# Group sums, means and magnitudes a piece further ahead, and another order of first loads and row sums, in a macaron layer on one core

**Profiler page.** The page is one execution under the profiler, slowest core; times in us unless marked ns, Lnnn a source line. Parts: engine busy times, 40 slices in busy tenths (PEclk is TensorE's granted clock), DMA queues, the critical chain, the costliest instruction groups (busy, mean ns, idle before and its releaser), DMA issues.

```text
span 964.9 us, 11459 instructions
## 1 busy us (share of the span) xinstructions
PE 882.9 (92%) x4175; PEld 419.2 (43%) x4240; DVE 479.4 (50%) x978; ACT 390.4 (40%) x738; POOL 58.1 (6%) x86
## 2 busy tenths in 40 slices
PE   0587999793999899999999999999999999999998
PEld 0433444341444334445545454644444444444443
DVE  5685777872342335554537373645334444333332
ACT  4665777551553235531211112225334443334331
POOL 1010000010000000000000000000001000000000
PEclk9898999897899989999999999999999999999999
DMA  9953552499244466764205050504434334532325
GB/s 245 222 136 85 131 131 55 86 202 171 66 110 88 88 142 142 152 110 88 55 3 86 1 88 1 88 12 82 88 72 66 66 66 89 96 78 55 55 55 131
DMA packets 257720, 91.20 MB, mean 95 GB/s; under 512 B 244224, under 2 KB 244224, under 8 KB 257664
## 3 DMA queue, kind: packets, MB, share of 16 engines
q1 hardware_dynamic: 257664, 90.47, 45.8%
HBM read 25.43 MB, written 4.19 MB: 31 GB/s over the span
## 4 chain that ended last, share of the span: by engine, by line
PE 83%; DMA 5%; DVE 4%; ACT 3%; issue 2%; SPq 1%; POOL 1%; ACTq 0%; DVEq 0%; POOLq 0%
PE gate_ps L969 22%; PE up_ps L969 20%; PE proj_ps L981 20%; PE up_ps L1055 6%; PE gate_ps L1055 6%; PE proj_ps L991 4%; DVE slots L708 1%; PE proj_ps L1066 1%; DMA slots<-slots 1%; DMA att_w<-in_L_ffn_w_gate_up_dram 1%; ACT att_w L536 1%; PE sum_ps L957 1%; DMA aw_raw<-in_L_ffn_w_gate_up_dram 1%; ACT slots L521 1%; ACT att_w L543 1%
## 5 line engine op out<-in xcount | busy, mean ns | idle before, releaser
L969 PE MATMUL gate_ps<-gu_w,xT 128*128 128x512 bf16 (+1 forms) x924 | 218.1, 378 | 32.0 <-ACT silu L500 21.7
L969 PE MATMUL up_ps<-gu_w,xT 128*128 128x512 bf16 (+1 forms) x927 | 215.0, 374 | 0.9
L981 PE MATMUL proj_ps<-down_w,slots 128*128 128x512 bf16 x941 | 209.9, 379 | 1.9 <-DMA slots<-slots 0.9
L695 DVE SCALAR_TENSOR_TENSOR slots<-up_ps,silu 128x512 f32<-128x512 f32 x128 | 88.5, 691 | 211.9 <-PE up_ps L969 181.6
L500 ACT ACTIVATE silu<-gate_ps 128x512 f32<-128x512 f32 x128 | 75.8, 592 | 210.8 <-PE gate_ps L969 210.8
L969 PEld LDWEIGHTS gate_ps<-gu_w,xT 128*128 128x128 f16 x944 | 92.5, 101 | 140.8 <-ACT silu L500 22.7
L981 PEld LDWEIGHTS proj_ps<-down_w,slots 128*128 128x128 f16 x960 | 93.8, 98 | 114.0 <-issue 1.4
L969 PEld LDWEIGHTS up_ps<-gu_w,xT 128*128 128x128 f16 x944 | 92.6, 101 | 105.8 <-issue 3.3
L510 ACT ACTIVATE o_buf<-slots 128x512 f32<-128x512 f32 x128 | 80.4, 628 | 98.7 <-DVE slots L695 98.5
L708 DVE SCALAR_TENSOR_TENSOR slots<-slots,inv 128x512 f16<-128x512 f32 x124 | 90.9, 744 | 8.5 <-ACT slots L521 8.5
L521 ACT ACTIVATE slots<-slots,inv 128x512 f16<-128x512 f32 x124 | 86.3, 711 | 19.1 <-POOL inv L459 19.1
(11 more groups left out here) (87 smaller groups left out, 708.5 us busy)
## 6 DMA issues: line engine op xcount, KB each, us to landing
aw_raw<-in_L_attn_w_qkv_dram SPq DMA_DIRECT2D x24, 256.0 KB, 2.9
aw_raw<-in_L_ffn_w_gate_up_dram SPq DMA_DIRECT2D x8, 512.0 KB, 4.3
att_w<-in_L_ffn_w_gate_up_dram SPq DMA_DIRECT2D x8, 512.0 KB, 4.2
out_dram<-xs SPq DMA_DIRECT2D x16, 256.0 KB, 2.6
xs<-in_L_attn_x_dram SPq DMA_DIRECT2D x3, 1024.0 KB, 7.1
aw_raw<-in_L_ffn_w_proj_dram SPq DMA_DIRECT2D x4, 512.0 KB, 3.9
att_w<-in_L_ffn_w_proj_dram SPq DMA_DIRECT2D x4, 512.0 KB, 3.8
aw_raw<-in_L_attn_w_proj_dram SPq DMA_DIRECT2D x8, 256.0 KB, 3.4
```

What stands on the lines that cost most here:

```text
L695: nc.vector.scalar_tensor_tensor(out=h_rows(i, q), in0=up_ps[:, j % 2, :], scalar=GU_OUT, in1=silu[:, j % 2, :], op0=ALU.mult, op1=ALU.mul ...
L969: mm = nc.tensor.matmul(ps[:, j % 2, first:first + width], xT(m)[:, t, r, k, :], gu_w[:, k, c:c + width], start=(k + r == 0), stop=(k == D ...
L981: mm = nc.tensor.matmul(proj_ps[:, use % 2, :], h_turned(i)[:, r, j, :], down_w[:, j, :], start=(r + j == 0), stop=(r == 1 and j == HC - 1))
```

**Old kernel.**

| what | value |
|---|---|
| time, median of 3 | 966.92 us (966.88 to 969.55) |
| profiled execution: its time; its span | 966.64 us; 964.9 us |
| TensorE matmul busy | 882.9 us, 92% of the span |
| VectorE, ScalarE, GpSimd busy | 50%, 40%, 6% |
| mean granted TensorE clock | 0.975 |
| DMA | 91.20 MB, mean 95 GB/s |
| chain that ended last | TensorE 83%, DMA 5%, VectorE 4%, ScalarE 3% |

**Reference program.**

```python
def ternary_quant(w_fp32, g=64):
    w = w_fp32.astype(bfloat16)
    w_g = w.reshape(-1, g)
    scale = clip(mean(abs(w_g), axis=-1, keepdims=True), 1e-08, None)
    q = clip(round(w_g / scale), -1, 1)
    return w + ((q * scale).reshape(w.shape) - w)

def ffn(x, w_gate_up, w_proj):                 # x (4,512,512), H = 2048
    gate, up = split(x @ ternary_quant(w_gate_up).T, 2, axis=-1)
    return rms_norm(silu(gate) * up) @ ternary_quant(w_proj).T

x = x + 0.5 * ffn(layernorm(x), w_gate_up, w_proj)
x = x + attention(layernorm(x), w_qkv, w_proj_attention, b_proj)
x = x + 0.5 * ffn(layernorm(x), w_gate_up, w_proj)
```

**Modification.** Group sums, means and magnitudes are formed one piece earlier against the rest of a piece's work, with one buffer more each for turned weights, magnitudes and scales; the cast to bf16 runs five pieces ahead in place of four. All four first tiles of x are loaded before piece 1; the turns of block 0's x are spread over two pieces, and the loads of blocks 1 and 2 and the turns of block 1's x come later in SyncE's queue. Units 0 and 1 of the attention weights are loaded before the first turn of h; the 16 row sums are spread over tiles 8 to 10 (6, 6 and 4), and their maximum is taken one tile earlier.

```diff
+def units_summed(i, q=None):
+    first, count = {8: (0, 6), 9: (6, 6), 10: (12, 4)}.get(i, (0, 0))
+    cuts = [first + count * k // QH for k in range(QH + 1)]
+    return range(cuts[0], cuts[QH]) if q is None else range(cuts[q], cuts[q + 1])
+
+def units_cut(i):
+    return range(4 * (i - 12), 4 * (i - 12) + 4) if 12 <= i < LAYER else range(0)
...
-        w_turn = [region(1024 * i, BF16) for i in range(4)]
-        w_twice = [region(4096 + 1024 * i, BF16) for i in range(3)]
-        w_scale = [region(7168 + 1024 * i, BF16) for i in range(2)]
-        w_hat = region(9216, BF16)
+        w_turn = [region(c, BF16) for c in (0, 1024, 2048, 3072, 14336)]
+        w_twice = [region(4096 + 1024 * i, BF16) for i in range(4)]
+        w_scale = [region(8192 + 1024 * i, BF16) for i in range(3)]
+        w_hat = region(11264, BF16)
...
 # SyncE
             def turn_piece(p):
                 sp.wait_ge(wb_done, p + 1)
-                if p >= 4:
-                    sp.wait_ge(wq_done, p - 3)
+                if p >= 5:
+                    sp.wait_ge(wq_done, p - 4)
...
             load_piece(0)
-            for t in range(2):
+            for t in range(TILES):
                 sp.dma_start(x_tile(0, t), x_v[0][:, t]).then_inc(x0_here[t], 16)
             load_piece(1)
-            for t in range(2, TILES):
-                sp.dma_start(x_tile(0, t), x_v[0][:, t]).then_inc(x0_here[t], 16)
             for p in range(PIECES):
                 turn_piece(p)
                 if p + 2 < PIECES:
                     load_piece(p + 2)
-                if p == 1:
+                if p in (1, 2):
+                    turn_x(0, 2 * p - 2)
+                    turn_x(0, 2 * p - 1)
+                if p == 3:
                     load_x(1)
-                    for t in range(TILES):
-                        turn_x(0, t)
-                if p == 4:
+                if p == 13:
                     load_x(2)
-                if 7 <= p < 7 + TILES:
-                    turn_x(1, p - 7)
+                if 9 <= p < 9 + TILES:
+                    turn_x(1, p - 9)
+            load_unit(0)
+            load_unit(1)
             turn_h(0)
...
             for i in range(EARLY, LAYER):
-                for u in range(4 * (i - EARLY), 4 * (i - EARLY) + 4):
-                    if u < UNITS:
-                        if u >= 2:
-                            sp.wait_ge(abs_done, u - 1)
+                for u in units_summed(i):
+                    if u >= 2:
+                        sp.wait_ge(abs_done, u - 1)
                         load_unit(u)
-                    else:
-                        w = u - UNITS
-                        if w == 0:
-                            sp.wait_ge(abs_done, UNITS)
-                            load_unit(0)
-                            load_unit(1)
-                        turn_unit(w)
-                        if w + 2 < UNITS:
-                            load_unit(w + 2)
+                for u in units_cut(i):
+                    if u == 0:
+                        sp.wait_ge(abs_done, UNITS)
+                        load_unit(0)
+                        load_unit(1)
+                    turn_unit(u)
+                    if u + 2 < UNITS:
+                        load_unit(u + 2)
                 if i > EARLY:
                     turn_h(i - 1)
                 turn_x(i // TILES + 1, i % TILES)
...
 # GpSimd
-                if i == 12:
+                if i == 11:
                     pool.wait_ge(gmax_done, 1)
                     nc.gpsimd.partition_all_reduce(gall[:, :], gmax[:, :], P, bass.bass_isa.ReduceOp.max)\
...
 # ScalarE
             to_bf16(0)
+            x_high(0, 0)
             to_bf16(1)
-            x_high(0, 0)
             twice_size(0)
             x_high(0, 1)
+            x_high(0, 2)
             group_means(0)
             to_bf16(2)
             twice_size(1)
-            x_high(0, 2)
             x_high(0, 3)
+            group_means(1)
             to_bf16(3)
+            twice_size(2)
+            to_bf16(4)
             for p in range(PIECES):
                 js = [divmod(j, EARLY) for j in step_pairs(p)]
                 if js:
                     silu_gate(js[0][1], js[0][0])
-                group_means(p + 1)
-                twice_size(p + 2)
+                group_means(p + 2)
+                twice_size(p + 3)
...
-                to_bf16(p + 4)
+                to_bf16(p + 5)
...
-                    if EARLY <= i < 12:
-                        row_sum(4 * (i - EARLY) + q)
+                    for u in units_summed(i, q):
+                        row_sum(u)
...
 # VectorE
-                if i == 11:
+                if i == 10:
                     largest_row_sums()
...
 # TensorE
             group_sums(0)
-            for t in range(2):
-                pe.wait_ge(xT_here[t], 16)
+            group_sums(1)
             for p in range(4):
-                group_sums(p + 1)
+                group_sums(p + 2)
                 pe.wait_ge(wq_done, p + 1)
                 for i in range(2):
+                    if p == 0:
+                        pe.wait_ge(xT_here[i], 16)
                     gate_up(i, 0, P * p, P)
             for p in range(4, PIECES):
-                group_sums(p + 1)
+                group_sums(p + 2)
```

More of the change, by code:

```diff
@@ L215, in region @@
             return att_w[:, first:first + 1024].bitcast(dt)
-        w_raw = (aw_raw[:, :, :].rearrange("p s d -> p (s d)"), att_w[:, 10240:12288].bitcast(F32))
+        w_raw = (aw_raw[:, :, :].rearrange("p s d -> p (s d)"), att_w[:, 12288:14336].bitcast(F32))
         w_row = (aw_hl[:, :, :].rearrange("p r n -> p (r n)").bitcast(BF16), bias[:, :].bitcast(BF16))
-        w_turn = [region(1024 * i, BF16) for i in range(4)]
-        w_twice = [region(4096 + 1024 * i, BF16) for i in range(3)]
-        w_scale = [region(7168 + 1024 * i, BF16) for i in range(2)]
-        w_hat = region(9216, BF16)
+        w_turn = [region(c, BF16) for c in (0, 1024, 2048, 3072, 14336)]
+        w_twice = [region(4096 + 1024 * i, BF16) for i in range(4)]
+        w_scale = [region(8192 + 1024 * i, BF16) for i in range(3)]
+        w_hat = region(11264, BF16)
         gate_ps = pb("gate_ps", [P, 2, 512], F32)
@@ L232, in macaron_kernel @@
         raw_here = [sem(f"raw_here{i}") for i in range(2)]
-        wt_here = [sem(f"wt_here{i}") for i in range(4)]
+        wt_here = [sem(f"wt_here{i}") for i in range(5)]
         xT_here = [sem(f"xT_here{t}") for t in range(TILES)]
@@ L321, in turn_piece @@
                 sp.wait_ge(wb_done, p + 1)
-                if p >= 4:
-                    sp.wait_ge(wq_done, p - 3)
-                sp.dma_start_transpose(w_turn[p % 4].rearrange("p (a m) -> p a m", a=8), w_row[p % 2])\
-                  .then_inc(wt_here[p % 4], 16)
+                if p >= 5:
+                    sp.wait_ge(wq_done, p - 4)
+                sp.dma_start_transpose(w_turn[p % 5].rearrange("p (a m) -> p a m", a=8), w_row[p % 2])\
+                  .then_inc(wt_here[p % 5], 16)
             def turn_x(m, t):
@@ L527, in to_bf16 @@
                     if p >= 2:
-                        act.wait_ge(wt_here[(p - 2) % 4], 16 * ((p - 2) // 4 + 1))
+                        act.wait_ge(wt_here[(p - 2) % 5], 16 * ((p - 2) // 5 + 1))
                     nc.scalar.activation(w_row[p % 2], w_raw[p % 2], ACT.Copy).then_inc(wb_done, 1)
@@ L532, in twice_size @@
                 if p < PIECES:
[L533 to L536, removed]
+                    act.wait_ge(wt_here[p % 5], 16 * (p // 5 + 1))
+                    if p >= 4:
+                        act.wait_ge(what_done, p - 3)
+                    nc.scalar.activation(w_twice[p % 4], w_turn[p % 5], ACT.Abs, scale=2.0).then_inc(w2_done, 1)
             def group_means(p):
@@ L540, in group_means @@
                     act.wait_ge(sums_done, p + 1)
-                    if p >= 2:
-                        act.wait_ge(size_done, p - 1)
-                    nc.scalar.activation(w_scale[p % 2], sum_ps[:, :], ACT.Copy, scale=1.0 / 128).then_inc(s_done, 1)
+                    if p >= 3:
+                        act.wait_ge(size_done, p - 2)
+                    nc.scalar.activation(w_scale[p % 3], sum_ps[:, :], ACT.Copy, scale=1.0 / 128).then_inc(s_done, 1)
             to_bf16(0)
+            x_high(0, 0)
             to_bf16(1)
-            x_high(0, 0)
             twice_size(0)
             x_high(0, 1)
+            x_high(0, 2)
             group_means(0)
@@ L731, in least_scale @@
                     dve.wait_ge(s_done, p + 1)
-                    nc.vector.tensor_scalar(w_scale[p % 2], w_scale[p % 2], 1e-8, None, ALU.max).then_inc(clip_done, 1)
+                    nc.vector.tensor_scalar(w_scale[p % 3], w_scale[p % 3], 1e-8, None, ALU.max).then_inc(clip_done, 1)
             def over_half(p):
                 dve.wait_ge(clip_done, p + 1)
-                nc.vector.tensor_tensor(w_twice[p % 3], w_twice[p % 3], w_scale[p % 2], ALU.is_gt).then_inc(over_done, 1)
```

(13 more changed lines are left out.)

**Predicted.** TensorE, busy 92% of the span, was taken to set the end, so the gain is its removed waits: 13.8 + 5.1 + 3 + 7 + 5 - 2 = 31.9 us, cut to 30. Forecast: 937 us, range 926 to 952.

**After the run.** Change in run time: -1.3%.

The changed kernel takes 954.4 us (median; 952.8 to 954.7) against 966.9 us before: a ratio of 0.9866, with a 95% interval of 0.9839 to 0.9893. It is faster by 12.5 us (1.3%, and the two kernels' runs don't overlap) in place of the 30 us forecast, and lies above the range. The profiled execution took 954.0 us, with a span of 952.2 us and a mean granted clock of 0.982.

What follows compares the result with a forecast made beforehand.

Steps and rivals of the forecast that it cites:

- the weights' stage: Stage before the first projection: 7 us from waits for magnitudes, 5 from the start, 2 lost to later turns of x.
- the first wait for a silu: TensorE's 16.7 us wait while unit 0's row sum holds ScalarE: 13.8 us won, some 3 us stay.
- The two waits for a silu: TensorE's waits of 16.7 and 5.1 us: 13.8 us won in the first, 5.1 us in the second.
- the whole second: TensorE's wait for the maximum of the row sums: taken a tile earlier, it goes, 5.1 us won.
- low clock: Matmuls after a wait for a silu run at the lower granted clock: 3 us won for both places.
- The sums' waits for magnitudes: In the weights' stage, group sums wait 8.4 us for magnitudes beyond the first wait: nearly all goes, 7 us won.
- The start: In the weights' stage, waits for turned x (7.5 us) and finished weights (9.0 us), together 16.5 us: 5 us won.
- That DMA would bind next: At the start, DMA moves 196 to 282 GB/s from 10 to 50 us and binds next: only 5 of 16.5 us won.
- The turns of the second block's x: In SyncE's queue they stand behind a piece's turn that waits for weights just finished: 2 us lost.
- The row sums: Attention weights' sums with earlier loads and maximum: 13.8 us and 5.1 us of silu waits, 3 us of low clock.
- a reserve: Off the whole sum: 31.9 us cut to 30 for what returns as other waits.

Runs made afterwards that it cites:

- the pieces' part alone: The changed kernel with the row-sum part undone, so units, sums and maximum are where they were before: 970.5 us against 966.7 us, ratio 1.0033.

**Why the prediction was right in its direction and wrong in its size.**

The main cause of the measured outcome is the new place of the attention weights' row sums: with that part alone the kernel took 949.5 us against 967.5 us. The other part, which makes group sums, means and magnitudes a piece earlier and moves the first loads and the turns of x, costs time: alone it took 970.5 us against 966.7 us. Together they give 954.4 us, some 1 to 2 us less gain than the two parts add up to (18.0 less 3.8); the cause of that remainder is open.

The step that failed is the weights' stage, forecast as 10 us won (7 + 5 - 2) and measured as a loss: the waits for magnitudes did not go, the start gained 0.8 us in place of 5, and the later turns of x cost 5.3 us in place of 2. A smaller miss is the size of the first wait for a silu.

**The two waits for a silu.** Before, ScalarE stood at the row sum of unit 0 with a silu behind it, and TensorE with it. With units 0 and 1 loaded earlier, ScalarE was to go on to unit 2. The forecast took 13.8 us out of this first wait (16.7 us) and the whole second (5.1 us), the one for the maximum of the row sums. The second went, and with it 3.0 us of low clock, as much as was put down for both places: before, the gate and up matmuls after it took 6.41 us (339.32 to 345.73 us) where 3.46 is the full-speed time. The first fell to 6.2 us, 10.5 less. The mechanism was right: TensorE now works on until ScalarE waits for unit 2. The term was mis-sized: two more gate/up pairs and one projection were counted, and only one pair and one projection came, 3.46 + 6.9 = 10.4 us. On the timeline before, three pairs stand ahead of the wait; in the changed kernel four and a projection do:

```profile
215.20 1.89 PE L969 MATMUL gate_ps<-gu_w,xT 128*128 128x512 bf16 x7
...
218.66 1.89 PE L969 MATMUL gate_ps<-gu_w,xT 128*128 128x512 bf16 x8
...
222.11 1.89 PE L969 MATMUL gate_ps<-gu_w,xT 128*128 128x512 bf16 x8
```

The diff shows where the other pair went. Six sums over the four steps of tile 8 fall as 1, 2, 1 and 2, so units 1 and 2 stand in the same step, and ScalarE meets unit 2 ahead of the third silu. Here are units 0, 1 and 2 on the timeline of the changed kernel, and the silu behind them:

```profile
229.57 0.61 ACT L603 ACTIVATE aw_hl<-aw_raw 128x512 f16<-128x512 f32 x1
...
232.73 0.61 ACT L603 ACTIVATE aw_hl<-aw_raw 128x512 f16<-128x512 f32 x1
...
247.06 0.63 ACT L603 ACTIVATE aw_hl<-aw_raw 128x512 f16<-128x512 f32 x1 [13.62 <-DMA aw_raw<-in_L_attn_w_qkv_dram]
...
247.69 0.58 ACT L510 ACTIVATE silu<-gate_ps 128x512 f32<-128x512 f32 x1
```

With one sum a step, as before, unit 2 would stand behind the third silu, and the two pairs of the forecast would come out. No run has the early loads with that spread, so this reading is argued from the code and the trace.

**The sums' waits for magnitudes, 7 us forecast as gone: this step failed.** Ahead of the group sums TensorE waited 8.4 us in all (the first wait, 13.0 us, not counted), and to make the magnitudes a piece earlier was to end that. From 60 to 180 us these waits were 6.0 us before, in seven waits, and 6.0 us after, in seven waits; the other 2.4 us fell in the start, at 48 us. The change moved the piece number by one on ScalarE, which makes the magnitudes, and on TensorE, which waits for them. Both ends moved, so the distance between them in the two queues stayed: step p + 1 of TensorE still waits for what ScalarE makes in step p behind a silu. In the changed kernel the order is silu, means, magnitudes, and then the sums come:

```profile
100.97 0.60 ACT L510 ACTIVATE silu<-gate_ps 128x512 f32<-128x512 f32 x1 [0.71 <-PE gate_ps L982]
...
101.47 1.02 ACT L553 ACTIVATE att_w<-sum_ps 128x1024 bf16<-128x1024 f32 x1
...
102.37 1.06 ACT L546 ACTIVATE att_w<-att_w 128x1024 bf16<-128x1024 bf16 x1
...
103.48 0.60 PE L970 MATMUL sum_ps<-att_w,group_ones 128*128 128x512 bf16 x2 [0.82 <-ACT att_w L546]
```

The silu waits for the gate half of a pair; 0.50 + 0.90 + 1.06 us later the magnitudes are there, while TensorE has only the up half, 1.73 us, to fill the time. With means and magnitudes put in front of the silu, in the kernel that also has the turns of the second block's x one place earlier, the waits vanished from 60 to 180 us and the kernel was 6.0 us faster (943.1 for 949.1 us).

**The start, 5 us of 16.5 forecast as won: mis-sized.** The first wide gate matmul starts at 47.8 us in place of 48.6: 0.8 us. The waits for turned x (7.5 us) and for finished weights (9.0 us) went, but the waits for magnitudes up to 60 us grew from 15.4 to 29.7 us, 2.2 us less in all. On ScalarE the magnitudes stood behind pieces not yet loaded or turned: it waited 2.28 us for a turn at 32.2 us and 1.98 us for a load at 42.1 us. That DMA would bind next was right, and too little was taken off for it: in the kernel with the turns put right, half the bytes of pieces 2 to 8 (1.8 MB less) brought that matmul 4.8 us earlier. To cast less far ahead doesn't help: with the cast four pieces ahead, as before, in place of five, and the turns of x moved along, the kernel was 3.4 us slower (952.5 for 949.1 us).

**The turns of the second block's x, 2 us forecast as lost: right in kind, too small.** TensorE's waits for these turns grew from 9.1 to 14.8 us, and with the turns one place earlier in SyncE's queue the kernel took 949.1 us, 5.3 less. The 2 us of the forecast are about what it costs once to issue the piece's turn and the load in front (1.23 + 0.58 us). But that recurs from tile to tile, the landing too grew (4.98 for 3.21 us at the last tile), and the tiles hang on each other: after the last of these turns VectorE stood still for 9.9 us until the matmuls that had waited for it were done.

By the kernels' times the weights' stage made 14.9 us of the miss: 10 were forecast as won, and 4.9 were lost (954.4 us against 949.5 with the row sums alone; by itself the part lost 3.8). The row sums made 3.9 us (21.9 forecast, 18.0 measured alone), most of it the first wait; the 1.9 us taken off the sum as a reserve went the other way. With the turns of x put right the kernel takes 949.1 us, as with the row sums alone. So what was forecast as 12 us won, the 7 and the 5, was worth nothing that these times show, until the magnitudes also went ahead of the silu.

**What to carry to other kernels.**

Making something a step ahead takes a wait away only if the maker moves against the one who waits: look at what stands ahead of it in the maker's queue, and if both loops shift by one, expect nothing. A queue that issues in order passes a held-back transfer's delay on to all behind it, so a transfer that the next step needs at once goes in front of one that waits for a buffer. And before a wait is priced by the work that can fill it, count through both queues, in the new order, in which step the wait will fall and what was done ahead of it already.

**What the runs showed of the hardware.**

The same wait did not always cost the same clock. Before the third of the four x tiles TensorE waited 2.56 us in the kernel before and 2.55 us with the row sums alone, after the same work; the rows that follow, first of the one, then of the other (gate_ps<-gu_w,xs is the gate matmul of such a tile):

```profile
69.57 1.90 PE L969 MATMUL gate_ps<-gu_w,xs 128*128 128x512 bf16 x8 [2.56 <-DMA xs<-xn]
```

```profile
69.50 3.59 PE L980 MATMUL gate_ps<-gu_w,xs 128*128 128x512 bf16 x8 [2.55 <-DMA xs<-xn]
```

In the first, eight matmuls ran at the upper clock level, 2.4 GHz (granted clock 1.00 from 69.5 to 71.3 us); in the second at the lower, 1.2 GHz (0.51), and took 1.7 us more. The first projection of the second kernel starts 1.8 us later (186.5 for 184.75 us), though the code up to there differs only in two loads issued just before it. The Trainium skill, TensorE: Matmul & The Clock Gate, Part 1, gives 215.7 ns from matmul to matmul of 512 columns at the upper level and 426.7 ns at the lower; the traces agree within 1% (1.73 us for eight at full speed, 216 ns each, and 339.32 to 342.71 us, 424 ns each, after the second wait for a silu). So a difference of 2 us between two single traces of this kernel can be the clock alone. From 60 to 90 us the granted clock is 0.89 in the trace of the kernel before and 0.83 in those of the changed kernel, of the row sums alone and of the pieces' part alone: measured against the trace of the row sums alone, the changed kernel's first projection is 4.6 us late, not 6.4.
